# Projections of the second part as three fp32r products, a new order of calls, and unread products in TensorE's idle stretches

### Which function is being tuned?

```python
def _layer(x, wqkv, qs, ksc, wo, lg, lb, w1, b1, w2, b2):
    h = shift_token(x)            # half of the features one token later
    qkv = h @ wqkv                # 128 -> 3 x 512
    q, k, v = jnp.split(qkv, 3, axis=-1)
    ...
    q = l2norm(q) * qs
    k = l2norm(k) * ksc
    q, k = rotary_xpos(q, k)
    o = local_attention(q, k, v)
    ...
    x = x + o @ wo
    h = shift_token(x)
    ...                           # layer norm
    h = h @ w1 + b1
    a, g = jnp.split(h, 2, axis=-1)
    h = a * jax.nn.gelu(g, approximate=False)
    x = x + h @ w2 + b2
    return x

x = x + _layernorm(_L0_attn_ref(_layernorm(x), ...))
x = x + _layernorm(_L0_ffn_ref(_layernorm(x), ...))
```

### What does the change do?

The projections multiply a high and a low fp32r half of the tokens by those of the weights, in three products for each of q, k and v. The token halves are made group by group: ScalarE copies the high half, VectorE subtracts it from the transposed tokens. The weight halves are made once a layer, by ScalarE and GpSimd. Memory is made for this: one weight tile in place of two, token tiles for two groups of four blocks, four slots of `V` in place of eight. The loops of TensorE, ScalarE, VectorE and GpSimd get another order. `awake(n)` issues n products that nothing reads, ahead of the first head; three more stand between the parts.

```diff
 # TensorE
+            def awake(n):
+                for _ in range(n):
+                    e.matmul(bank(3), xh[:, 0:P], xh[:, 0:512], start=True, stop=True)
...
             def qkv(a):
-                tok = HT[b][:, kb * P:(kb + 1) * P]
-                e.matmul(bank(QB), tok, wqkv[l][:, 0:512], start=True, stop=True)
-                e.matmul(bank(KB), tok, wqkv[l][:, 512:1024], start=True, stop=True).then_inc(p_qk.up(a), 1)
+                hi, lo = HTh[g % 2][:, r * P:(r + 1) * P], HTl[g % 2][:, r * P:(r + 1) * P]
+
+                def product(b, i):
+                    cols = slice(512 * i, 512 * i + 512)
+                    q.wait_ge(*w_w[l, i])
+                    e.matmul(bank(b), hi, Wh[:, cols], start=True, stop=False)
+                    e.matmul(bank(b), hi, Wl[:, cols], start=False, stop=False)
+                    return e.matmul(bank(b), lo, Wh[:, cols], start=False, stop=True)
+
+                product(QB, 0)
+                product(KB, 1).then_inc(p_qk.up(a), 1)
...
-                e.matmul(bank(VB), tok, wqkv[l][:, 1024:1536], start=True, stop=True).then_inc(p_v.up(a), 1)
+                product(VB, 2).then_inc(p_v.up(a), 1)
...
             projv(0, 0)
+            awake(10)
             projv(0, 1)
+            awake(8)
             for k in range(4, NTL):
                 smax(0, k)
+                awake(1)
             mrow(0)
+            awake(8)
...
+            q.wait_ge(*a_eh[NH - 1, NTL - 1])
+            for _ in range(3):
+                e.matmul(bank(3), identF[:], WO[:, 0:4, :], start=True, stop=True)
             q.wait_ge(*d_y[NH - 1, 1])
...
 # TensorE, loop over blocks
                 scores2(k)
+                for g in due(k, 2):
+                    gate(g, 2)
                 if k in (3, 6):
                     xT(1 + k // 3)
                 for g in due(k, 0):
                     shift(g)
-                for g in due(k, 2):
-                    gate(g, 2)
+                qkT(k + 1, 0)
+                for g in due(k, 4):
+                    down(g)
+                for g in due(k, 1):
+                    hT(g)
+                for g in due(k, 3):
+                    up(g, 1)
                 if k + 2 < NA:
                     qkv(k + 2)
-                for g in due(k, 1):
-                    hT(g)
-                for g in due(k, 4):
-                    down(g)
-                qkT(k + 1, 0)
-                for g in due(k, 3):
-                    up(g, 1)
+                for g in due(k, 2):
+                    up(g, 0)
                 av2(k - 1)
+                eT(k)
                 for g in due(k, 1):
                     gate(g, 1)
-                for g in due(k, 2):
-                    up(g, 0)
-                eT(k)
                 qkT(k + 1, 1)
                 for g in due(k, 3):
                     up(g, 2)
-                proj2(k - 1)
                 for g in due(k, 4):
                     if g + 4 < NG:
                         xT(g + 4)
+                proj2(k - 1)
...
 # ScalarE
             def xT(g, bk=FB):
-                e.copy(HT[b][0:64, kb * P:kb * P + 512], bank(bk)[0:64, :])
-                e.copy(HT[b][64:P, kb * P + 1:kb * P + 513], bank(bk)[64:P, :]).then_inc(a_xT.up(g), 1)
+                e.copy(HTh[g % 2][0:64, 0:512], bank(bk)[0:64, :])
+                e.copy(HTh[g % 2][64:P, 1:513], bank(bk)[64:P, :]).then_inc(a_xT.up(g), 1)
+
+            def apart_hi(l):
+                q.wait_ge(ld[f"wqkv{l}"], 16)
+                q.wait_ge(*(p_v[15] if l else p_sc[NH - 1, NTL - 1]))
+                for i in range(3):
+                    cols = slice(512 * i, 512 * i + 512)
+                    e.copy(Wh[:, cols], wqkv[:, cols]).then_inc(a_w.up((l, i)), 1)
...
 # ScalarE, loop over blocks
                 exps(k)
                 for g in due(k, 2):
                     gate(g, 2)
+                if k + 2 < NA:
+                    square(k + 2)
                 for g in due(k, 1):
                     hT(g)
-                if k + 2 < NA:
-                    square(k + 2)
+                if k == 13:
+                    apart_hi(1)
+                qkT(k + 1, 0)
                 for g in due(k, 2):
                     gelu(g)
-                qkT(k + 1, 0)
+                if k + 2 < NA:
+                    values2(k + 2)
                 outT(k - 1)
                 for g in due(k, 1):
                     gate(g, 1)
-                if k + 2 < NA:
-                    values2(k + 2)
+                qkT(k + 1, 1)
                 eT(k)
-                qkT(k + 1, 1)
...
 # GpSimd
+            def split(l):
+                for i in range(3):
+                    cols = slice(512 * i, 512 * i + 512)
+                    q.wait_ge(*a_w[l, i])
+                    e.tensor_tensor(Wl[:, cols], wqkv[:, cols], f32(Wh[:, cols]), ALU.subtract).then_inc(w_w.up((l, i)), 1)
...
 # VectorE
+            def low(g, bk=FB):
...
+                e.tensor_tensor(lo[0:64, 0:512], bank(bk)[0:64, :], f32(hi[0:64, 0:512]), ALU.subtract)
+                e.tensor_tensor(lo[64:P, 1:513], bank(bk)[64:P, :], f32(hi[64:P, 1:513]), ALU.subtract).then_inc(d_xl.up(g), 1)
...
 # VectorE, loop over blocks
+                softmax(k)
                 if k < 6:
                     onward_stats(8 + 4 * (k // 3), k % 3, 4)
-                softmax(k)
+                if k in (3, 6):
+                    low(1 + k // 3)
                 norms(k + 1)
+                for g in due(k, 3):
+                    up(g, 1)
                 for g in due(k, 0):
                     norm(g)
                 normalise(k)
                 for g in due(k, 4):
                     down(g)
+                if k < 6:
+                    onward_rest(8 + 4 * (k // 3), k % 3, 4)
                 if k + 2 < NA:
                     squares(k + 2)
-                for g in due(k, 3):
-                    up(g, 1)
                 if k + 2 < NA:
                     rotate(k + 2)
+                for g in due(k, 4):
+                    if g + 4 < NG:
+                        low(g + 4)
+                for g in due(k, 3):
+                    up(g, 2)
                 for g in due(k, 2):
                     up(g, 0)
-                for g in due(k, 3):
-                    up(g, 2)
+                add(k - 1)
                 if k == 26:
                     finish(4)
-                if k < 6:
-                    onward_rest(8 + 4 * (k // 3), k % 3, 4)
-                add(k - 1)
```

More of the change, by code:

```diff
@@ L188, in program @@
         HT0, qr0, tm, sq = (tile(n) for n in (NT + 2, 1024, 1024, 1024))
-        tile(2)
-        wqkv0 = tile(1536)
-        wqkv, wo, w1, w2, b1, lnp, qks, tabl = [], [], [], [], [], [], [], []
+        wqkv = tile(1536)
+        Wh = tile(1536).bitcast(F32R)
+        HT1 = tile(NT + 2)
+        HTh, HTl = [[T[:, 513 * i:513 * i + 513].bitcast(F32R) for i in range(2)] for T in (HT0, HT1)]
+        wo, w1, w2, b1, lnp, qks, tabl = [], [], [], [], [], [], []
         for l in range(DEPTH):
             own_or_v = tile if l else from_v
-            wqkv.append(tile(1536) if l else wqkv0)
             wo.append(own_or_v(512).rearrange("p (c n) -> p c n", c=4))
@@ L201, in program @@
             tabl.append((tile(4 * 512) if l else area_qk).rearrange("p (f k s d) -> p f k s d", f=2, k=8, s=2))
-        HT = [HT0, tile(NT + 2)]
+        OT = tile(512)
+        sc8 = [tile(8) for _ in range(3)]
+        Wl = tile(1536).bitcast(F32R)
         KT = [tile(4 * (NT + DH)).rearrange("p (c n) -> p c n", c=4) for _ in range(NB)]
         QT = [tile(512).rearrange("p (c n) -> p c n", c=4) for _ in range(2)]
-        V = tile(8 * 512).rearrange("p (k n) -> p k n", k=8)
+        V = tile(4 * 512).rearrange("p (k n) -> p k n", k=4)
         VS = tile(8 * 512).rearrange("p (k n) -> p k n", k=8)
@@ L208, in program @@
         ss = [tile(16) for _ in range(3)]
-        sc8 = [tile(8) for _ in range(3)]
         nmx = [tile(8) for _ in range(2)]
@@ L214, in program @@
         ET = [tile(1024).rearrange("p (h n) -> p h n", h=8) for _ in range(2)]
-        OT = tile(512)
         H = tile(512).rearrange("p (k d) -> p k d", k=4)
@@ L347, in program @@
         a_xT = signal("a_xT", groups)
+        d_xl = signal("d_xl", groups)
+        thirds = [(l, i) for l in range(DEPTH) for i in range(3)]
+        a_w = signal("a_w", thirds)
+        w_w = signal("w_w", thirds)
         a_sq = signal("a_sq", blocks)
@@ L357, in program @@
         a_ge = signal("a_ge", groups)
-        d_fz = signal("d_fz", ["HT0", "HT1", "KT", "VS", "PT"])
+        d_fz = signal("d_fz", ["KT", "VS", "PT"])
         d_band = signal("d_band", [0])
@@ L417, in fb_before @@
             key = tuple(key) if len(key) > 1 else key[0]
-            return {"xT": a_xT, "sh": a_sh, "dn": d_dn, "hT": a_hf, "gate": a_gate, "up": d_up}[kind][key]
+            return {"xT": d_xl, "sh": a_sh, "dn": d_dn, "hT": a_hf, "gate": a_gate, "up": d_up}[kind][key]
         def sync(e):
@@ L513, in sync @@
```

(72 more changed lines are left out.)

### Where does the old version spend its time?

The page is one execution under the profiler, slowest core; times in us unless marked ns, Lnnn a source line. Parts: engine busy times, 40 slices in busy tenths (PEclk is TensorE's granted clock), DMA queues, the critical chain, the costliest instruction groups (busy, mean ns, idle before and its releaser), DMA issues. The chain is left out here.

```text
span 1460.2 us, 27899 instructions
## 1 busy us (share of the span) xinstructions
PE 1346.2 (92%) x9304; PEld 1057.4 (72%) x9304; DVE 1222.4 (84%) x3713; ACT 1002.4 (69%) x2376; POOL 405.9 (28%) x482
## 2 busy tenths in 40 slices
PE   5999999999999999999999999997888999999886
PEld 3577888888888888788788788875555666665663
DVE  6488998898889998999899998875888878887875
ACT  3467777777777777777777767773556778778573
POOL 1023232221231232333424243223223422222211
PEclk9699999999999999999999999998889999999999
DMA  5022112211121122111211113201200101100100
GB/s 140 1 44 45 39 30 45 44 30 30 37 52 30 30 45 44 30 30 34 55 30 30 34 41 74 54 23 48 65 15 19 23 19 23 23 13 22 31 12 22
DMA packets 40665, 53.24 MB, mean 36 GB/s; under 512 B 11678, under 2 KB 23882, under 8 KB 40522
## 3 DMA queue, kind: packets, MB, share of 16 engines
q1 hardware_dynamic: 40522, 51.46, 15.4%
HBM read 9.89 MB, written 1.05 MB: 7 GB/s over the span
## 5 line engine op out<-in xcount | busy, mean ns | idle before, releaser
L1152 ACT ACTIVATE t<-PS 128x512 f32<-128x512 f32 (+3 forms) x384 | 190.1, 495 | 69.1 <-DVE PS L1663 34.1
L1676 DVE TENSOR_TENSOR t<-t 128x512 fp32r<-128x512 f32 (+3 forms) x384 | 211.0, 553 | 7.1 <-ACT t L1153 7.0
L1153 ACT ACTIVATE t<-PS 128x512 fp32r<-128x512 f32 (+3 forms) x384 | 190.3, 496 | 0.0
L740 PE MATMUL PS<-t 128*128 128x512 f32 (+3 forms) x384 | 138.3, 360 | 23.3 <-ACT t L1186 21.6
L1309 ACT ACTIVATE t<-PS,t 128x128 f32<-128x128 f32 x256 | 113.3, 463 | 67.3 <-DVE t L1930 67.3
L1502 POOL TENSOR_TENSOR t<-t 128x16 f32<-128x16 f32 x32 | 92.9, 2902 | 231.5 <-DVE t L1777 231.5
L1466 POOL TENSOR_TENSOR t<-t 128x256 f32<-128x256 f32 x64 | 39.3, 614 | 417.3 <-DVE t L1696 396.5
L664 PE MATMUL PS<-t 128*128 128x512 f32 (+3 forms) x384 | 139.1, 378 | 7.8 <-DVE t L1651 3.8
L689 PE MATMUL PS<-t 128*128 128x512 f32 (+3 forms) x384 | 138.7, 361 | 2.7 <-DMA t<-t 2.2
L1648 DVE CUSTOM_DVE_ANT_0 PS<-PS,t 128x256 f32<-128x256 f32 (+3 forms) x256 | 124.9, 489 | 18.0 <-PE PS L664 17.4
L690 PE MATMUL PS<-t 65*128 65x512 f32 (+3 forms) x384 | 135.1, 352 | 0.0
(11 more groups left out here) (207 smaller groups left out, 3708.2 us busy)
## 6 DMA issues: line engine op xcount, KB each, us to landing
t<-t SPq DMA_DIRECT2D x184, 128.0 KB, 2.2
t<-t SPq DMA_DIRECT2D x62, 256.0 KB, 3.5
t<-in_c_rot SPq DMA_DIRECT2D x4, 512.0 KB, 5.7
t<-in_L_ffn_wqkv SPq DMA_DIRECT2D x2, 768.0 KB, 6.3
t<-in_L_attn_Wv SPq DMA_DIRECT2D x2, 512.0 KB, 7.1
out<-t SPq DMA_DIRECT2D x4, 256.0 KB, 2.3
t<-in_L_ffn_w SPq DMA_DIRECT2D x2, 341.0 KB
t<-in_L_attn_x SPq DMA_DIRECT2D x2, 256.0 KB, 3.3
```

The lines of the kernel that those rows point to most:

```text
L740: e.matmul(dst, F2[:, jb, :], Eh[:, o:o + n], start=(jb == 0), stop=False)
L1152: e.activation(Es[:, k % NS, 0:n], b[:, 0:n], ACT.Exp).then_inc(a_es.up((t, k)), 1)
L1153: e.activation(Eh[:, o:o + n], b[:, 0:n], ACT.Exp).then_inc(a_eh.up((t, k)), 1)
L1676: e.tensor_tensor(El[:, o:o + n], Es[:, k % NS, 0:n], f32(Eh[:, o:o + n]), ALU.subtract).then_inc(d_el.up((t, k)), 1)
```

### How long did it take before?

| what | value |
|---|---|
| time, median of 3 | 1465.6 us (1462.86 to 1467.23) |
| profiled execution | 1462.05 us, span 1460.2 us |
| TensorE (PE) busy | 1346.2 us, 92% |
| VectorE (DVE) busy | 1222.4 us, 84% |
| ScalarE (ACT) busy | 1002.4 us, 69% |
| GpSimd (POOL) busy | 405.9 us, 28% |
| granted TensorE clock, mean | 0.976 |

### What did the forecast say?

The prediction took TensorE as the second part's busiest engine (94.6 of 100 us), in a chain of waits with ScalarE and VectorE. It summed 1465.6 - 10 (projections, order) - 8 (unread products) = 1447.6 us, predicting 1447, between 1431 and 1462.

### Did it help?

About level: a run takes 0.35% less time than it did.

The changed kernel takes 1460.47 us (median of 20 runs, 1452.71 to 1466.22) against 1465.8 us (median of 20, 1461.96 to 1471.12): ratio 0.9965, 95% interval 0.9955 to 0.9976. The forecast was 1447 us; the measured 1460.47 us lies inside its range of 1431 to 1462 us, but the gain, about 5 us, is under a third of the 18.6 us that the sum had. The profiled execution took 1464.22 us, at the slow end of the 20, so the traces are compared by stretches and not by their ends.

What follows compares the result with a forecast made beforehand.

Steps and rivals of the forecast that it cites:

- the sum: Whole kernel: 1465.6 us less 10 us for projections and order in the second part, less 8 us for unread products, 1447.6 us.
- 10 us off for them and the order together: Second part: 10 us taken for the fp32r projections and new order, not counting all of the 21 us on TensorE.
- a saving of 21 us: Second part, 32 blocks: nine fp32r products for three full-precision ones, 1.94 us in place of 2.58 on TensorE.
- the 0.65 us a block: Second part's projections: TensorE's saving with starts estimated 0.215 us apart at full clock, half of the first part's 0.43.
- these subtractions, as eight: Second part: VectorE gets eight subtractions, named as added work without a price of their own.
- its way to the other side: Clock falls anyway, unread products delay real ones, splitting before the first projection and VectorE's work cost more: about 1473 us; slower 0.09.
- the new order, counted as nothing: Second part's loops: maxima and scores start sooner, projections go behind the transposes; given nothing of its own.
- The unread products: First part, 30 to about 62 us: if they keep the clock high, some 20 us of gapless work takes half; 8 us counted.
- The three products at the border, counted as nothing: Between the two parts: three unread products, given no gain in the forecast.

### Why was the prediction wrong: the products cost some 18 us, the order of calls brought 17?

**The cause of the small gain.** Three parts were changed together, and they pull against each other. With the new order of calls alone the kernel took 1447.85 us, 17.5 us under the 1465.31 us of the kernel before in the same runs. With the unread products added to the order it took 1441.84 us, 21.6 us under the 1463.39 us of the kernel before in its runs. With the fp32r projections added to both, which is the change, it takes 1460.47 us. So the split projections cost 18.6 us (17.4 by the ratios to the kernel before in each set of runs). The forecast had taken 10 us off for them and the order together, on the ground of TensorE's shorter work, and had given the order nothing of its own; it was the order that paid for the products. That the sum came within 13 us of the measured time is luck: it was some 28 us too low for the products and 17 us too high for the order.

**Step that failed: TensorE's busy time was taken for its weight.** The sum began with TensorE busy for 94.6 of 100 us and counted 10 us of a saving of 21 us. The saving was there (2.07 to 2.25 us a block in place of 2.58), if smaller than the 0.65 us a block that half of the low clock's 0.43 us gave, since starts at the full clock lay 0.23 us apart. In the sum of a loop it was worth nothing. With six of the nine products left out, the kernel took 1462.78 us, no less than with all nine, and where the granted clock was 1.00 in both, four blocks took 50.18 us in place of 50.12. TensorE does hold up one iteration in four: with less work on it that one went from 10.38 to 9.74 us, but the one in which VectorE subtracts went from 13.83 to 14.48. The page "Perfetto Trace Analysis" of the Trainium skill, section Identifying the Most-Contended Engine, says that the busy share of matmuls is not a good measure of how close a kernel is to its roofline. Nor was it one here of what less work on TensorE would bring: it was busy for 91.7 of 100 us in the changed kernel, and no time came back.

**Why the products cost time.** The traced execution of the changed kernel spans 20.5 us more than that with the order and the unread products but unsplit projections (1462.3 and 1441.8 us). Of these, 8.2 us lie before the first scores of the second part, 2.9 in its first six blocks, 6.4 from block 6 to block 27 and 3.0 behind. Three places show, the first by a run, the second by the traces and in part by the same run, the third by the traces alone:

- VectorE subtracts the low token halves, two times 0.7 us a group, between the rotation of one block and the maxima of the next. It has no gap there, and ScalarE's exponentials waited 3.79 us where they waited 1.19 us without the products: 1.65 us of this is the stretch of casts and subtractions, and 0.94 us is VectorE reaching it later after the block's first scores. The prediction had named these subtractions, as eight (there are sixteen, a pair for each of eight groups), but set no price on them. Cut to 8 columns, with TensorE's work kept, the kernel took 1453.57 us, some 6 us less, and four blocks 48.97 us in place of 50.32. The 48.71 us of the unsplit projections are not far from that, so in the steady loop the subtractions are most of the cost.
- At the border of the parts the splitting stands ahead of the end of the first part on in-order engines. VectorE did 3.4 us of subtractions before an operand (L1779) that TensorE waited for. VectorE, then TensorE, of the changed kernel:

```profile
998.34 0.21 DVE L1832 CAST t<-t 64x1 fp32r<-64x1 f32 x2
998.57 0.68 DVE L1833 TENSOR_TENSOR t<-PS,t 64x512 fp32r<-64x512 f32 x1
...
1001.72 0.43 DVE L1779 TENSOR_TENSOR t<-t 128x256 fp32r<-128x256 f32 x1
```

```profile
1002.20 1.12 PE L756 MATMUL PS<-t 128*128 128x128 f32 x4 [3.87 <-DVE t L1779]
1003.99 3.68 PE L765 MATMUL PS<-t 128*128 128x64 f32 x16 [0.68 <-ACT t L1212]
```

  The same two of the kernel with the order and the unread products, but unsplit projections:

```profile
995.83 0.66 PE L750 MATMUL PS<-t 128*128 128x128 f32 x4 [0.71 <-DVE t L1742]
997.17 2.00 PE L759 MATMUL PS<-t 128*128 128x64 f32 x16 [0.68 <-ACT t L1198]
```

  TensorE stood idle for 3.87 us and the granted clock was at 0.5 from 999 to 1008 us, so that sixteen small products took 3.68 us in place of 2.00. The first scores of block 0 came at 1023.21 us against 1015.01, though the first part was no later (its last head 0.6 us sooner). With VectorE's subtractions cut to 8 columns the same wait of TensorE was 2.11 us, the sixteen products still took 3.68 us, and the first scores came at 1016.69 us, about 2 us of it already there in the first part. The prediction had this chain only as its way to the other side and put nothing of it into the sum. Moving the splitting to another place of the border was not tried.
- With the split projections TensorE stands idle for longer before the same release, and the clock falls sooner. In the iteration of block 27 VectorE does the same in both kernels; TensorE of the changed kernel, then with unsplit projections:

```profile
1370.59 1.15 PE L988 MATMUL PS<-t 128*64 128x64 f32 x32
1375.55 1.09 PE L969 MATMUL PS<-t 128*128 128x128 f32 x4 [3.80 <-DVE t L2006]
1377.31 1.09 PE L969 MATMUL PS<-t 128*128 128x128 f32 x4 [0.67 <-DVE t L2006]
```

```profile
1353.62 1.15 PE L974 MATMUL PS<-t 128*64 128x64 f32 x32
1357.26 0.63 PE L955 MATMUL PS<-t 128*128 128x128 f32 x4 [2.48 <-DVE t L1953]
1359.02 1.08 PE L955 MATMUL PS<-t 128*128 128x128 f32 x4 [1.14 <-DVE t L1953]
```

  The idle time is 3.80 us in place of 2.48: after the block's first scores TensorE is done 0.50 us sooner, and VectorE's release comes 0.82 us later. The four transposes behind it take 1.09 us in place of 0.63 (granted clock 0.50 and 1.00), and the iteration 18.34 us in place of 16.67. How the 18.6 us divide between the subtractions, the clock and other waits is not shown beyond this.

**Step that was mis-sized: the new order, counted as nothing.** It was said to start maxima and scores sooner, and then given no price. Alone it took 8.7 us out of the first six blocks and some 1.5 us out of every four from block 15 to block 27 (48.60 to 48.70 us for 50.08 to 50.30); blocks 11 to 15, with a fall of the clock, took 1.5 us more than before. In the trace one reason shows: VectorE's wait of 0.68 us for ScalarE's squares is gone, which now stand ahead of the return of a group's features. What each of the moved calls brings was not tried.

**The unread products: the mechanism right, the size right only where the clock holds.** Forecast were 8 us, if the clock stayed at its high level from 30 to 62 us. The stretch after those products, in the changed kernel and in the one with one product in place of three, which has the same first part (start:end, length, busy us of PE, PEld, DVE, ACT, POOL, granted clock, DMA share, GB/s):

```profile
44.00:62.00 18.00, 17.88 (x40) 9.33 (x40) 8.58 (x30) 8.86 (x18) 0.00 (x0) 0.53 0.00 0
```

```profile
44.00:62.00 18.00, 16.98 (x82) 10.68 (x82) 11.37 (x40) 10.74 (x23) 0.00 (x0) 1.00 0.01 1
```

In the first the clock held until about 44 us and then fell: the third head starts at 106.74 us, 1.8 us sooner than the 108.54 us before. In the second it held throughout: 100.20 us, 8.3 us sooner. Of five traces with unread products the clock fell in three and held in two. The times of the changed kernel fit this, though the execution at 0.985 has no trace: 1452.71 us at a mean granted clock of 0.985, 1466.22 us at 0.973. Over whole runs the products were worth some 6 us beside the new order (1441.84 against 1447.85 us, intervals just touching). The three products at the border, counted as nothing, seem to have a share in that: from the last head to the first scores of block 0 pass 54.42 us with them and 56.08 without (both with the new order and unsplit projections), at a granted clock of 1.00 and 0.95 from 985 to 1020 us. That is one trace of each.

### What carries over to other kernels?

A busy share of 94% on a matmul engine is no price for its work: look first at whether the period is repeated by a chain through other engines, here maxima, exponentials and normalising, and cost a change by what it adds to them. Operands that must be split for a cheaper product need an engine to split them; if that engine's timeline has no gap at the place, expect the split to cost its full length once per group (here 1.05 us of subtractions taken out gave 1.1 to 1.4 us back), and look also at each border where older work of that engine stands behind it. When one change holds three parts, time them apart: here the best of the combinations of the three that were run is the order of calls with the unread products, without the split projections.

### What did the runs show of the hardware?

- Less work on TensorE went with a lower granted clock: with two thirds of the projections left out the ten runs had means of 0.962 to 0.973, with all of them 0.973 to 0.985, and the times were not better. The clock shows its two levels, 1.2 and 2.4 GHz, as 0.50 and 1.00 in short stretches; the same four transposes took 1.09 us at the low one and 0.63 us at the high one. That the clock is gated between these two rates by how busy the engine has been is what the Trainium skill says ("TensorE: Matmul & The Clock Gate", section What's actually happening). The traces agree: after TensorE's idle times of 3.87 and 3.80 us the products ran at 0.50; after the 2.48 us the next four ran at 1.00, and those behind a further 1.14 us of idling at 0.50.
- Products of 512 columns started 0.43 us apart at the low level, in the kernel before, and 0.23 us at the high one, a little over half.
- The same program of the first part ran at a clock of 0.53 from 44 to 62 us in one execution and of 1.00 in another, 6.5 us apart by the start of the third head (106.74 and 100.20 us).
